# State sum by transposes, four steps on other engines, and other group sizes in a one-core vision tower

**Trace summary.** How to read it: one execution, slowest core, us unless ns; L and a number is a source line. 1 busy time by engine, 2 the same in 40 slices (tenths; PEclk the granted TensorE clock), 3 DMA queues, 4 the chain that set the end, 5 groups by cost and what they waited for, 6 DMA issues and landing times.

```text
span 649.6 us, 10399 instructions
## 1 busy us (share of the span) xinstructions
PE 571.8 (88%) x3361; PEld 488.8 (75%) x3361; DVE 481.3 (74%) x922; ACT 290.3 (45%) x684; POOL 378.0 (58%) x437
## 2 busy tenths in 40 slices
PE   4957879896799999789999997799998899987996
PEld 3746668784699999568888875688886788866785
DVE  1162886899877877997787799978898866556664
ACT  1154766455544444464534463554442343233342
POOL 3354696675456545656665556676666465453674
PEclk8665958996899999899999997999999799996999
DMA  9784240713046342204533520354442165542872
GB/s 260 272 283 146 73 147 3 265 74 146 3 112 214 92 164 87 80 2 138 178 109 103 174 77 13 93 150 172 141 150 86 34 200 195 187 171 47 278 249 73
DMA packets 41826, 88.34 MB, mean 136 GB/s; under 512 B 9580, under 2 KB 34476, under 8 KB 35500
## 3 DMA queue, kind: packets, MB, share of 16 engines
q1 hardware_dynamic: 41772, 87.68, 41.3%
HBM read 77.24 MB, written 10.40 MB: 135 GB/s over the span
## 4 chain that ended last, share of the span: by engine, by line
PE 62%; DVE 17%; issue 5%; ACT 5%; DMA 4%; POOL 3%; SPq 2%; DVEq 0%; POOLq 0%; ACTq 0%
PE post L768 13%; PE sums L768 11%; PE gate_up L768 9%; PE linear_up L768 9%; PE y_sum L768 9%; PE pre L768 8%; DVE state L1258 5%; DVE fills L1249 3%; PE fills L768 3%; DMA scratch<-expert_w 3%; DVE dts L1225 2%; DMA w<-w_store 1%; POOL read L1466 1%; ACT scratch L1033 1%; DVE scratch L1364 1%
## 5 line engine op out<-in xcount | busy, mean ns | idle before, releaser
L1466 POOL TENSOR_TENSOR read<-state,c_all 128x504 f32<-128x504 f32 (+1 forms) x120 | 145.6, 1217 | 119.2 <-DVE state L1258 86.0
L1258 DVE TENSOR_TENSOR_SCAN state<-a_bar,fills 128x504 f32<-128x504 f32 (+1 forms) x120 | 133.2, 1110 | 11.2 <-POOL read L1466 2.1
L768 PE MATMUL y_sum<-read,ident 128*128 128x252 f32 (+1 forms) x480 | 129.6, 399 | 7.9 <-POOL read L1466 4.5
L1485 POOL TENSOR_TENSOR scratch<-scratch 128x252 f32<-128x252 f32 (+1 forms) x120 | 81.4, 679 | 93.8 <-DVE scratch L1379 88.5
L1033 ACT ACTIVATE scratch<-scratch 128x252 f32<-128x252 f32 (+1 forms) x120 | 47.5, 396 | 156.3 <-DVE scratch L1364 156.1
L768 PE MATMUL sums<-hid,w 128*128 128x252 f32 (+1 forms) x480 | 102.5, 374 | 4.4 <-POOL hid L1494 4.4
L768 PEld LDWEIGHTS y_sum<-read,ident 128*128 128x128 f32 x480 | 90.8, 213 | 20.5 <-issue 4.9
L1033 ACT ACTIVATE a_bar<-dts,decay 128x245 f32<-128x245 f32 (+1 forms) x240 | 99.7, 470 | 4.2 <-DVE dts L1233 2.9
L768 PE MATMUL gate_up<-t_high,w 128*128 128x252 f32 (+1 forms) x360 | 88.7, 316 | 5.6 <-DVE logits L1324 2.2
L768 PE MATMUL linear_up<-t_high,w 128*128 128x252 f32 (+1 forms) x360 | 86.0, 309 | 7.2 <-ACT mix_w L1033 6.4
L1364 DVE TENSOR_SCALAR scratch<-gate_up,vec 128x252 f32<-128x252 f32 (+1 forms) x120 | 54.4, 453 | 50.9 <-PE gate_up L768 49.8
(11 more groups left out here) (166 smaller groups left out, 875.3 us busy)
## 6 DMA issues: line engine op xcount, KB each, us to landing
w<-w_store SPq DMA_DIRECT2D x40, 1152.0 KB, 5.6
route_rows<-mix_rows SPq DMA_DIRECT2D x192, 63.0 KB, 3.0
w_store<-w SPq DMA_DIRECT2D x8, 1152.0 KB, 5.0
scratch<-expert_w SPq DMA_DIRECT2D x16, 384.0 KB, 5.8
w<-expert_w SPq DMA_DIRECT2D x1, 2304.0 KB
route_rows<-mix_rows SPq DMA_DIRECT2D x48, 36.0 KB, 2.8
w_embed<-embed_w SPq DMA_DIRECT2D x3, 256.0 KB, 3.6
x_patch<-patches SPq DMA_DIRECT2D x1, 756.0 KB, 6.0
```

The costliest lines, as they stand in the source:

```text
L768: return nc.tensor.matmul(out, lhsT, rhs, start=start, stop=stop, skip_group_check=shared, is_transpose=turned)
L1258: dve.tensor_tensor_scan(pair(state, i, c), pair(a_bar, i, c), pair(fills, i, c), 0.0, ALU.mult, ALU.add).then_inc(scanned.sem, 1)
L1466: pool.tensor_tensor(by_state(pair(read, i, c)), by_state(pair(state, i, c)), c_all[:, n:n + 2, 0:tok(c)], ALU.mult).then_inc(read_out.sem, 1)
L1485: pool.tensor_tensor(glu[:, 0:tok(c)], product[un % 2][:, 0:tok(c)], g_one[un % 2][:, 0:tok(c)], ALU.mult)\
```

**Timings so far.**

| | before |
|---|---|
| median of 3 runs (lowest to highest) | 653.54 us (652.72 to 654.14) |
| profiled execution: own time, span | 651.45 us, 649.6 us |
| mean granted TensorE clock | 0.917 |
| TensorE matmul busy | 571.8 us (88%), 3361 instructions |
| VectorE busy | 481.3 us (74%), 922 |
| ScalarE busy | 290.3 us (45%), 684 |
| GpSimd busy | 378.0 us (58%), 437 |
| DMA | 88.34 MB, mean 136 GB/s |

**Computes.**

```python
# x: 1152 tokens x 192 features, h = patches @ W.T + b
z = h_in @ W_in.T * sigmoid(h_in @ W_gate.T)           # 384 channels
dt_in, B, C = split(z @ W_xproj.T)                     # 96, 16, 16
dt = softplus(dt_in @ W_dt.T + b_dt)
A_bar = exp(dt[..., None] * A)                         # 16 states per channel
state = associative_scan(A_bar, (dt * z)[..., None] * B)   # along the 36 tokens of an image
y = sum_over_states(state * C) + D_skip * z
x1 = h_in + y @ W_out.T
h = h + x1 + ffn(rmsnorm(x1))                          # two residual additions
t = rmsnorm(layernorm(h)) ; route = softmax(top4(t @ gate_w.T + gate_b))
out = h_norm + sum_over_experts(route_e * expert_e(t))
```

**Patch.** The cuts become 6, 7, 7, 7, 5. The state sum is formed turned: each half of the `read` tile is the stationary operand of a transpose with the identity, which accumulates tokens x channels in `y_sum`; once per block ScalarE copies that to SBUF, two transposes turn it back, and VectorE reads the result. The relu of the step size (`delta_max`) goes from VectorE to ScalarE, the residual addition of `h1` and the low part `t_low` from VectorE to GpSimd. The table of costs and the constants of `schedule()` get other values, and so the order of turns is another.

```diff
-CUTS = (4, 7, 7, 7, 7)
+CUTS = (6, 7, 7, 7, 5)
...
+def y_turns(j):
+    return [[("y_copy", j)], [("y_back", j)], [("y", j)]]
...
-                start = max(at[engine], ready + HOP)
+                start = max(at[engine], ready)
...
-                at[engine] = ready = start + us * (0.25 + 0.75 * size)
+                at[engine] = start + us * (0.25 + 0.75 * size)
+                ready = at[engine] + LATENCY[engine]
...
-    "advance": (("V", 1.2),), "read": (("G", 1.25),), "collect": (("P", .85),), "y": (("V", .48),),
+    "advance": (("V", 1.13),), "read": (("G", 1.2),), "collect": (("P", .45),), "y": (("V", .43),),
+    "y_copy": (("S", .5),), "y_back": (("P", .25),),
...
-WAIT_WEIGHT = 1.4
-BEFORE_SPAN = 18.0
-AFTER_SPAN, LAST_AFTER_SPAN = 18.2, 16.5
-EXPERT_SPAN, LAST_EXPERT_SPAN = 20.8, 24.3
+WAIT_WEIGHT = 0.86
+BEFORE_SPAN = 17.1
+AFTER_SPAN, LAST_AFTER_SPAN = 19.0, 22.0
+EXPERT_SPAN, LAST_EXPERT_SPAN = 26.2, 21.6
...
             def collect(c, i):
...
+                h = tok(c) // 2
                 for k in range(2):
-                    last = mm(half(y_sum, c, 0), ident[:, :], half(read[:, i % READ_SLOTS, :], c, k),
-                              r == 0 and k == 0, r == STEPS_PER_BLOCK - 1 and k == 1)
+                    for m in range(ROW_TILES):
+                        first = k * tok(c) + m * h
+                        last = mm(y_sum[0:h, m * P:(m + 1) * P], read[:, i % READ_SLOTS, first:first + h],
+                                  ident[:, :], r == 0 and k == 0 and m == 0,
+                                  r == STEPS_PER_BLOCK - 1 and k == 1, True, True)
+            def y_back(c, j):
+                pe.wait_ge(y_copied.sem, y_copied.at(c, j + 1))
+                h = tok(c) // 2
+                for m in range(ROW_TILES):
+                    last = mm(y_sum[:, 2 * P + m * h:2 * P + (m + 1) * h], y_rows[0:h, m * P:(m + 1) * P],
+                              ident[0:h, 0:h], m == 0, m == ROW_TILES - 1, True, True)
...
+            def y_copy(c, j):
+                act.wait_ge(pe_y.sem, pe_y.at(c, STEPS_PER_BLOCK * (j + 1)))
+                h = tok(c) // 2
+                activate(y_rows[0:h, :], y_sum[0:h, 0:2 * P], ACT.Copy).then_inc(y_copied.sem, 1)
...
             def y_block(c, j):
-                dve.wait_ge(pe_y.sem, pe_y.at(c, STEPS_PER_BLOCK * (j + 1)))
+                dve.wait_ge(pe_turned.sem, pe_turned.at(c, j + 1))
...
# delta_abs, ScalarE:
+                    activate(us[:, c % 2, j, 0:tok(c)], half(pre_of(c), c, j % 2), ACT.Relu, bias=col("dt_b", j))\
+                        .then_inc(v_max.sem, 1)
# VectorE:
-            def delta_max(c, part):
...
-                dve.tensor_tensor(h0, h0, y1, ALU.add).then_inc(h1_ready.sem, 1)
...
-            def t_low_rest(c, _):
...
# GpSimd:
+            def t_low_rest(c, _):
+                pool.wait_ge(t_high_ready.sem, t_high_ready.at(c, 1))
+                pool.tensor_tensor(t_low[:, :, 0:tok(c)], t_in[:, :, 0:tok(c)], t_high[:, :, 0:tok(c)].bitcast(F32),
+                                  ALU.subtract).then_inc(t_low_ready.sem, 1)
+            def h1(c, _):
+                y1, h0 = y1s[:, c % 3, :, 0:tok(c)], h0s[:, c % 3, :, 0:tok(c)]
+                pool.wait_ge(y2_added.sem, y2_added.at(c, 1))
+                pool.tensor_tensor(h0, h0, y1, ALU.add).then_inc(h1_ready.sem, 1)
```

More of the change, by code:

```diff
@@ L108, in before_scan @@
     turns += [[("xproj", 0), ("dt_in", 0)], [("bc_copy", 0), ("bc_high", 0)],
-              [("bc_low", 0), ("delta", 0), ("delta_abs", 0)], [("delta_max", 0)], [("delta", 1), ("delta_abs", 1)],
-              [("delta_max", 1), ("delta_exp", 0), ("factor", 0)]]
+              [("bc_low", 0), ("delta", 0), ("delta_abs", 0)], [("delta", 1), ("delta_abs", 1)],
+              [("delta_exp", 0), ("factor", 0)]]
     for k in range(FACTORS):
@@ L176, in scan_turns @@
             if (i - 1) % STEPS_PER_BLOCK == 0:
-                turns.append([("y", (i - 2) // STEPS_PER_BLOCK)])
+                turns += y_turns((i - 2) // STEPS_PER_BLOCK)
     return turns
+def y_turns(j):
+    return [[("y_copy", j)], [("y_back", j)], [("y", j)]]
 def scan_end(c):
-    return [[("collect", SCAN_STEPS - 2)], [("collect", SCAN_STEPS - 1)], [("y", NJ - 1)]]
+    return [[("collect", SCAN_STEPS - 2)], [("collect", SCAN_STEPS - 1)]] + y_turns(NJ - 1)
 def needed(c, step, i):
@@ L195, in needed @@
     if step == "dt_in":
-        return [(0, "delta_max", 1)] if c == 1 else []
+        return [(0, "delta_abs", 1)] if c == 1 else []
     if step == "delta_abs":
@@ L240, in schedule @@
     out, given, ended = [], set(), {}
-    free = {e: 0.0 for e in "PVSG"}
+    free = {"P": 4.0, "V": 4.0, "S": 10.0, "G": 4.0}
     streams, reading = [], [0.0]
@@ L340 @@
 COST = {
-    "embed": (("P", .85),), "embedded": (("S", .9),), "mean": (("P", .85),), "center": (("V", .68),),
-    "square": (("S", .62),), "variance": (("P", .9),), "roots": (("V", .3),), "power": (("G", 1.),),
+    "embed": (("P", .87),), "embedded": (("S", .9),), "mean": (("P", .85),), "center": (("V", .6),),
+    "square": (("S", .56),), "variance": (("P", .9),), "roots": (("V", .18),), "power": (("G", 1.),),
     "spread": (("P", .45),), "scale": (("V", 1.5),), "inproj": (("P", 1.7),),
-    "gate": (("S", .36),), "z": (("V", .42),), "xproj": (("P", 1.27),), "dt_in": (("S", .45),),
@@ L345 @@
[L345 to L348, removed]
-    "advance": (("V", 1.2),), "read": (("G", 1.25),), "collect": (("P", .85),), "y": (("V", .48),),
+    "gate": (("S", .32),), "z": (("V", .38),), "xproj": (("P", 1.27),), "dt_in": (("S", .45),),
@@ new lines @@
+    "bc_copy": (("V", .36),), "bc_high": (("S", .36),), "bc_low": (("V", .4),), "delta": (("P", .65),),
+    "delta_abs": (("S", 1.2),), "delta_exp": (("S", .75),), "factor": (("S", .9),),
+    "poly": (("V", .7),), "log1p": (("V", .72),), "drive": (("G", 2.2),), "c_spread": (("P", .25),),
+    "c_copy": (("S", .52),), "decay": (("S", .82),), "fill": (("P", .25),), "drive_b": (("V", .6),),
+    "advance": (("V", 1.13),), "read": (("G", 1.2),), "collect": (("P", .45),), "y": (("V", .43),),
+    "y_copy": (("S", .5),), "y_back": (("P", .25),),
@@ L350 @@
     "outproj": (("P", 1.27),), "y1_add": (("V", .6),), "square2": (("S", .62),), "variance2": (("P", .9),),
[L351 to L354, removed]
+    "roots2": (("V", .18),), "power2": (("G", 1.),), "spread2": (("P", .23),),
@@ L355 @@
+    "scale2": (("V", .78),), "ffn_up": (("P", 1.7),), "ffn_tanh": (("S", .36),), "ffn_product": (("V", .78),),
+    "down": (("P", 1.7),), "h1": (("V", .55), ("G", 1.25)), "mean3": (("P", .85),), "center3": (("V", .58),),
+    "square3": (("S", .62),), "variance3": (("P", .9),), "roots3": (("V", .18),), "power3": (("G", 1.),),
     "spread3": (("P", .45),), "scale3": (("V", 1.5), ("G", 1.3)),
-    "t_high": (("S", .62),), "t_low": (("V", .7),), "x_logits": (("P", .9),), "x_topk": (("V", 2.2),),
+    "t_high": (("S", .62),), "t_low": (("G", 1.25),), "x_logits": (("P", .9),), "x_topk": (("V", 2.2),),
@@ L357 @@
     "x_exp": (("S", .3),), "x_route": (("V", 1.2),), "x_turn": (("P", .25),), "x_mix": (("S", .7),),
-    "x_start": (("P", .85),), "x_gate": (("P", .57),), "x_linear": (("P", .57),), "x_min": (("V", .45),),
-    "x_tanh": (("S", .36),), "x_one": (("S", .36),), "x_low": (("V", .45),), "x_gated": (("V", .55),),
-    "x_glu": (("G", .7),), "x_scale": (("G", .7),), "x_down": (("P", .43),), "x_finish": (("V", 1.2),),
+    "x_start": (("P", .85),), "x_gate": (("P", .6),), "x_linear": (("P", .6),), "x_min": (("V", .43),),
@@ L361 @@
+    "x_tanh": (("S", .33),), "x_one": (("S", .4),), "x_low": (("V", .41),), "x_gated": (("V", .34),),
+    "x_glu": (("G", .68),), "x_scale": (("G", .68),), "x_down": (("P", .47),), "x_finish": (("V", 1.2),),
     "split_w1": (("S", 1.), ("G", 2.)),
 }
-TWO_PORTS = {"x_gated", "poly", "log1p", "t_low", "bc_low"}
-HOP = 0.12
-WAIT_WEIGHT = 1.4
-BEFORE_SPAN = 18.0
-AFTER_SPAN, LAST_AFTER_SPAN = 18.2, 16.5
-EXPERT_SPAN, LAST_EXPERT_SPAN = 20.8, 24.3
+TWO_PORTS = {"x_gated", "poly", "log1p", "bc_low"}
@@ L370 @@
+LATENCY = {"P": 0.22, "V": 0.12, "S": 0.1, "G": 0.14}
+WAIT_WEIGHT = 0.86
+BEFORE_SPAN = 17.1
+AFTER_SPAN, LAST_AFTER_SPAN = 19.0, 22.0
+EXPERT_SPAN, LAST_EXPERT_SPAN = 26.2, 21.6
 SPLIT_SPAN = (2.0, 36.0)
@@ L449, in vit_tower @@
         y = sb("y", [P, NJ, TM])
+        y_rows = sb("y_rows", [HM, 2 * P])
         squares2 = sb("squares2", [P, 2, TM])
@@ L556, in vit_tower @@
         pe_y = signal("pe_y", SCAN_STEPS)
+        y_copied = signal("y_copied", NJ)
+        pe_turned = signal("pe_turned", NJ)
         y_ready = signal("y_ready", NJ)
@@ L888, in collect @@
                 pe.wait_ge(read_out.sem, read_out.at(c, i + 1))
+                h = tok(c) // 2
                 for k in range(2):
-                    last = mm(half(y_sum, c, 0), ident[:, :], half(read[:, i % READ_SLOTS, :], c, k),
-                              r == 0 and k == 0, r == STEPS_PER_BLOCK - 1 and k == 1)
-                last.then_inc(pe_y.sem, 1)
```

(28 more changed lines are left out.)

**Outcome.** Run time went down by 2.9%.

The changed kernel takes 633.65 us (median of four runs, 631.88 to 637.73) against 653.36 before: a ratio of 0.9707 with a 95% interval of 0.9657 to 0.9756. It is 19.7 us faster. The profiled execution took 634.48 us, its span is 632.6 us, and its mean granted clock is 0.896 (0.917 before).

A forecast was written before the change was run, and what follows sets the result against it. TensorE-bound stretches (roughly 260 us) were taken to alternate with VectorE-bound ones (about 120 us); 653.5 - 21 - 6 - 12 + 9 = 623.5, plus 3.5 us for chain and GpSimd load, gave 627 us, range 608 to 644.

The forecast's parts named there:

- 120 sums lose 0.45 us each, 21 us net at the end: State sum on TensorE: 54 us freed in all, about 51 sums in TensorE-bound stretches give 23 us, less 2 for turns.
- The three steps off VectorE, half counted, 6 us: Low part (1288 ns), residual addition (946 ns) and three relus leave VectorE; half counted for three groups where VectorE bounds: 6 us.
- The head grows by 9 us, the end loses 12, 3 us net: New cuts: six-image first group lengthens the chain before its scan by 9 us; five-image last group saves 12 us.
- Weights streaming in keep the end from shrinking in proportion: After the last scan step, some 130 us with experts near 50: streaming weights limit the smaller last group's saving to 12 us.
- The longer chain per block and GpSimd's load, 3.5 us: Each block's copy, turn and product, plus GpSimd's added work, were charged 3.5 us on top of 623.5.
- the granted clock falls to half wherever TensorE idles: Idling between short transposes halves TensorE's clock, the head costs 20 us rather than 9, time near 662 us; slower: chance 0.09.

**Why the prediction was right, and where its steps missed.**

The forecast was 627 us with a range of 608 to 644, the measured time 633.65 us. Direction and range held. The sum behind it did not: it added up independent terms, and its failing step is that addition. Alone, the new sum brought 3.0 us and the cuts 7.2, and the three steps nothing on top of the cuts: about 10 of the 19.7 us. That terms of 21, 6 and 3 us, less 3.5, came within 7 us of the measured time is in part luck: the first was far too large for the sum alone, the other two too small for their worth in the whole.

The main cause of the 19.7 us is the relief of TensorE and of VectorE together, on top of cuts that shorten what follows the last scan step (by 7.4 us with the cuts alone). With the new cuts the kernel took 645.1 us with neither, 646.0 with only the transposes, 647.7 with only the three steps off VectorE, and 632.9 with both. These kernels also differ in the order of turns: the 646.0 was measured in the changed kernel's order, the others in that of the old table. In the changed kernel's order the three steps without the transposes took 639.7 us (the mean of 635.96 and 643.52, the two runs behind its ratio of 0.9812), so there VectorE's relief may be worth some microseconds without the transposes. That the two together bring more than each added up holds either way, by about 16 or about 9 us by the ratios, the second with an uncertainty nearly as large. The clearest pair is in the order of the old table: the new sum brought 3.0 us to the kernel before and 14.8 us to the kernel with the new cuts and the three steps moved. That TensorE's time in the sum is on the path was shown by adding a product of 0.43 us to each sum of the changed kernel: it took 653.3 us, no faster than before. This is more than the old sum costs, so that run does not give the worth of the transposes.

Point by point:

- **"120 sums lose 0.45 us each, 21 us net at the end."** The size per sum was about right for groups of seven images: four transposes take 0.44 us from start to start at full clock, where the two products took 0.85. It was too large for the smaller groups, as the transposes always send 4 x 128 columns and the products as many as there are tokens; an estimate from 1.7 ns per column of a product gives 0.29 us for six images, 0.17 for five, and 41 us for all 120 sums where the prediction had 54. The worth of 21 us was too large in every pair of runs: putting the old sum back in the kernel otherwise changed cost about 6 us in the changed kernel's order (two runs) and 14.8 us in the order of the old table. Alone, the new sum brought 3.0 us (649.4 us, ratio 0.9955). The prediction said that VectorE's limit takes the rest; in the kernel before with the new sum alone it took nearly everything.
- **"The three steps off VectorE, half counted, 6 us."** Mis-sized. Put back on VectorE they cost 12.4 us (646.0 us) for 13.5 us more of busy VectorE, so nearly each microsecond counts once TensorE is relieved. With the old sum, in the order of the old table, they brought nothing (647.7 us for 645.1 with the cuts alone).
- **"The head grows by 9 us, the end loses 12, 3 us net."** The head was sized right, but it should not have been added in full. With the new cuts alone the first scan starts 9.3 us later (at 54.5 us for 45.2), yet the last scan step ends only 1.4 us later: most of the delay is made up on the way. The end, counted from that step as in the prediction, shrinks by 7.4 us (130.4 to 123.0), not 12. So the cuts alone bring 7.2 us (645.1 us), not 3. Putting the old ones back in the changed kernel costs 14.3 us (648.0 us), or 11.4 us in the order of the old table. In the changed kernel the very end hardly gains: the last interval, from the end of the fourth group's experts to the end of the last one's, shrinks by 3.1 us, from 63.4 to 60.3. Putting the old cuts back lengthens all of the last three intervals, from 94.3, 74.7 and 60.3 us to 99.0, 80.6 and 64.4. A likely reason, which no run isolates, is that the scan and the post stage of the last group, with five images for seven, lie beside the experts of the groups before it.
- **"Weights streaming in keep the end from shrinking in proportion."** The traces go the same way: the end shrank by less than the 12 us. The chain of waits of the changed kernel, from 590 us, in order of time (start, duration, what):

```profile
590.97 6.99 DMA w<-w_store
...
602.85 5.85 DMA w<-w_store
...
613.60 7.17 DMA w<-w_store
```

In the stretch from 590 to 625 us these loads make 57.2% of the chain. Their size is that of the weights of a pair of experts, 1152 KB, whatever the number of images. That they set the end is read from the chain and not shown by a run; none shortened them.
- **"The longer chain per block and GpSimd's load, 3.5 us."** It can't be told apart from the rest. GpSimd's addition took 1554 ns, its low part 1246, where VectorE had 946 and 1288.
- **The way to a slower kernel, "the granted clock falls to half wherever TensorE idles".** This happened in part, but the head cost 9.3 us and not 20. The mean clock fell from 0.917 to 0.896, so the time at half the clock grew from 2 x 0.083 x 649.6 = 108 us to 2 x 0.104 x 632.6 = 132 us. Some of what the transposes freed may have been paid back there, though far from all.
- **The new order**, of which the prediction said nothing: the order laid by the old table and constants gave 632.9 us with all else changed, the same as the new one. In kernels with the old sum or the old cuts the two orders gave different times, though with intervals that touch (below).

What stays open: how much of the 11 to 14 us of the cuts, and of the interplay, belongs to the order that each kernel gets from the same rules. Every edit of the costs or the cuts lays all turns anew, and the same parts in two orders differed by 3.7 us (new sum, three steps moved, old cuts: 648.0 and 644.3 us) and by about 7 us by the ratios (old sum, three steps moved, new cuts: 0.9812 and 0.9917). The kernel with new cuts, both reliefs undone and the changed kernel's order was not run. Nor was the cost of the copy and the turn back measured by itself.

**What to carry to other kernels.**

Where two engines feed each other step by step and each is busy 85 to 91% of a stretch (here 276 and 296 of 325 us), relief of one can move the limit to the other and buy almost nothing (3.0 us for the new sum alone); size such changes as a pair, and don't drop one because it measured as no gain alone. In a pipeline of groups, a later start of the first scan need not reach the end (9.3 us became 1.4 here), and a smaller last group shortened the last three intervals, not only the very end. Before crediting a tuned order, run the same parts with the old one; and before crediting a part, see how far the order alone moves the time.

**What the runs showed of the hardware.**

**The granted clock went with the form of the sum.** In the profiled executions every kernel that sums by full products has a mean clock of 0.917 to 0.934 (the kernel before 0.917, the cuts alone 0.923, the old sum in the changed kernel 0.934 and in the old order 0.924), and every one that sums by transposes alone 0.878 to 0.896. The changed kernel with one product added to each sum, all transposes still there, came back to 0.929. The clock falls in lulls of TensorE behind the end of a group's experts. Windows of TensorE behind the second group's experts, before (they end at 389.8 us): stretch, busy, granted clock, DMA share, GB/s.

```profile
388.00:392.00 4.00, 2.40 (x16) 0.92 0.19 48
392.00:396.00 4.00, 3.34 (x10) 0.50 0.00 0
396.00:400.00 4.00, 3.27 (x17) 0.73 0.00 0
400.00:404.00 4.00, 3.78 (x26) 1.00 0.00 0
```

And after, behind the experts of the same group (they end at 401.1 us):

```profile
400.00:404.00 4.00, 1.96 (x9) 0.72 0.19 48
404.00:408.00 4.00, 2.80 (x13) 0.50 0.00 0
408.00:412.00 4.00, 1.41 (x6) 0.50 0.00 0
412.00:416.00 4.00, 3.99 (x17) 0.57 0.13 20
```

Half the clock is 1.2 GHz, the full one 2.4. In this lull the half clock lasts about 14 us after, against about 7 before (twice the missing share of each window, added up); behind the third group's experts there is no such difference. TensorE's busy time in the 8 us from 392 is 6.61 us before, and in the 8 us from 404 after 4.21.

The Trainium skill, in "TensorE: Matmul & The Clock Gate", section "Part 4: PE-mode transpose", states that the full clock does not engage for transposes. The mean clocks go the same way, but transposes among products did run at the full clock (the 0.44 us of a sum above), and with a product added to each sum the mean was as high as with products alone. The transposes also leave TensorE idle for longer, and no run held one of the two fixed, so which of them lowers the clock stays open.

**An fp32 transpose cost half of an fp32 product per column.** At full clock two transposes of 128 columns take 0.22 us, 0.86 ns a column, and the product of 252 columns 0.43 us, 1.7 ns a column. The Trainium skill, in "TensorE: Matmul & The Clock Gate", section "Terms", gives the transpose mode as 4 times as fast for fp32; in this case the factor is 2, and the measurement decides. The sum gains that factor and nothing from its shape: both forms send about the same number of columns, 2 x 252 and 4 x 128.
